# One fixed block per expert, overflow in 64-row units, and a first block picked on chip, in the second mixture of a two-layer vision tower

**Trace summary.** How to read it: one execution, slowest core, us unless ns; L and a number is a source line. 1 busy time by engine, 2 the same in 40 slices (tenths; PEclk the granted TensorE clock), 3 DMA queues, 4 the chain that set the end, 5 groups by cost and what they waited for, 6 DMA issues and landing times.

```text
span 417.9 us, 6533 instructions
## 1 busy us (share of the span) xinstructions
PE 398.2 (95%) x2217; PEld 269.5 (64%) x2218; DVE 174.4 (42%) x477; ACT 94.9 (23%) x218; POOL 118.2 (28%) x108
## 2 busy tenths in 40 slices
PE   8998999999999999999889999997999999999984
PEld 5556776778656556556656666753677777777762
DVE  0468876353211211211373885675222332232242
ACT  1042333350121111112132653220111111111110
POOL 0074202322002233321146850214023422332220
PEclk9999999999999999999999999999999999999999
DMA  8799926800071113511295495871111221121114
GB/s 259 225 425 427 430 81 231 331 2 27 25 298 27 25 25 77 198 34 20 48 386 178 131 402 230 312 230 26 27 27 25 30 45 25 27 40 36 27 19 127
DMA packets 19727, 58.10 MB, mean 139 GB/s; under 512 B 3867, under 2 KB 14764, under 8 KB 17388
## 3 DMA queue, kind: packets, MB, share of 16 engines
q1 hardware_dynamic: 15276, 51.33, 33.0%
q0 software_dynamic: 4416, 6.29, 9.0%
HBM read 50.86 MB, written 6.76 MB: 138 GB/s over the span
## 4 chain that ended last, share of the span: by engine, by line
PE 64%; DMA 13%; issue 12%; DVE 6%; ACT 2%; SPq 1%; POOL 1%; POOLq 0%; DVEq 0%
PE psum L745 14%; PE psum L771 9%; DMA out<-phase_buffers,add_index 7%; PE psum L617 5%; PE psum L711 4%; PE psum L696 4%; PE psum L822 4%; DMA sums<-phase_buffers,add_index 4%; PE psum L486 3%; PE psum L544 3%; PE psum L561 3%; PE psum L759 2%; PE psum L599 2%; PE psum L639 2%; PE psum L527 1%
## 5 line engine op out<-in xcount | busy, mean ns | idle before, releaser
L745 PE MATMUL psum<-expert_slots,row_buffers 128*128 x304 | 109.4, 498 | 0.5 <-ACT row_buffers L953 0.5
L771 PE MATMUL psum<-expert_slots,phase_buffers 128*128 x328 | 75.0, 380 | 2.1 <-DVE phase_buffers L1267 2.1
L745 PEld LDWEIGHTS psum<-expert_slots,row_buffers 128*128 128x128 f32 x304 | 55.1, 190 | 30.9 <-issue 11.1
L771 PEld LDWEIGHTS psum<-expert_slots,phase_buffers 128*128 128x128 f32 x328 | 60.4, 190 | 9.8 <-issue 2.6
L960 ACT ACTIVATE phase_buffers<-psum 128x352 f32<-128x352 f32 (+1 forms) x48 | 25.0, 520 | 166.0 <-PE psum L745 93.2
L1286 DVE TENSOR_SCALAR phase_buffers<-psum,slot_weights 128x256 f32<-128x256 f32 x24 | 11.6, 484 | 77.8 <-PE psum L774 51.2
L411 POOL DMA_INDIRECT out<-phase_buffers,add_index x13 | 20.7, 1590 | 78.0 <-DVE phase_buffers L1286 78.0
L1260 DVE TENSOR_TENSOR phase_buffers<-phase_buffers,psum 128x352 f32<-128x352 f32 x28 | 14.6, 521 | 57.7 <-ACT phase_buffers L960 57.7
L1267 DVE COPY phase_buffers<-psum 128x512 f32<-128x512 f32 (+1 forms) x48 | 27.1, 607 | 25.2 <-PE psum L759 25.2
L403 POOL DMA_INDIRECT row_buffers<-normalized,gather_index x26 | 25.9, 997 | 36.2 <-issue 15.5
L381 POOL TENSOR_TENSOR expert_slots<-phase_buffers,consts 128x576 f32<-128x576 f32 x24 | 29.1, 1233 | 22.2 <-PE psum L561 17.0
(11 more groups left out here) (159 smaller groups left out, 451.6 us busy)
## 6 DMA issues: line engine op xcount, KB each, us to landing
expert_slots<-in_experts SPq DMA_DIRECT2D x9, 2176.0 KB, 10.1
expert_slots<-in_experts SPq DMA_DIRECT2D x9, 2048.0 KB, 17.9
expert_slots<-in_patches SPq DMA_DIRECT2D x6, 288.0 KB, 4.5
phase_buffers<-values SPq DMA_DIRECT2D x12, 144.0 KB
normalized<-xln SPq DMA_DIRECT2D x8, 128.0 KB, 8.7
out<-h SPq DMA_DIRECT2D x8, 128.0 KB, 4.6
expert_slots<-in_tok_w SPq DMA_DIRECT2D x6, 128.0 KB, 4.8
attn_bias<-in_attn_bias SPq DMA_DIRECT2D x2, 288.0 KB, 3.3
```

Of the source, the lines that this page charges most:

```text
L745: last = mm(PS[:, bank, 0:seg], xbT[par][:, c, :], W[:, bass.ds(off, seg)], start=(c == 0), stop=(L == 1 and c == 1))
L771: last = mm(y, actT[:, f * P:(f + 1) * P], W[:, bass.ds(e * SLOT + base + f * D, D)], start=(f == 0), stop=(L == 1 and f == FCH[L] - 1))
```

**Old kernel.**

| | before |
|---|---|
| time, median of 3 runs (lowest to highest) | 420.22 us (419.91 to 421.31) |
| the profiled execution: its time, its span | 419.69 us, 417.9 us |
| TensorE busy (matmul) | 398.2 us, 95% |
| VectorE, GpSimd, ScalarE busy | 174.4, 118.2, 94.9 us |
| granted clock of TensorE | full in all 40 slices of the page |
| matmuls of the up-projections, both mixtures (L745) | 304 instructions, 109.4 us |
| matmuls of the down-projections, both mixtures (L771) | 328 instructions, 75.0 us |
| adds of the second mixture to memory (L411) | 13; with the last block, 14 blocks |

**Computes.**

```python
scores = jax.nn.sigmoid((x_flat @ gate.T + bias).astype(jnp.float32))      # (576, 9)
top_scores, selected = jax.lax.top_k(scores, 2)
top_scores = top_scores / (jnp.sum(top_scores, axis=-1, keepdims=True) + EPS)
cw = jnp.einsum('tk,tke->te', top_scores, jax.nn.one_hot(selected, 9))
for e in range(9):                      # hidden width 704
    h = jax.nn.silu(x_flat @ ew1[e].T) * (x_flat @ ew3[e].T)
    out = out + cw[:, e:e + 1] * (h @ ew2[e].T)
```

**Change tried.** In the second mixture every expert gets exactly one block of 128 rows, blocks 0 to 8. Rows beyond an expert's first 128 go to units of 64 rows, each unit for one expert, and two units share a block. The output rows 0 to 63 and 64 to 127 of such a block are computed by separate matmuls, with the weights of two experts that are loaded again from memory into a ring of eight of the nine weight slots, each after the slot's own expert is done. The rows of block 0 are no longer gathered from memory: one-hot matrices built from the ranks pick them from the normalized tokens by ten products on chip. The first block's work is put between the steps of the routing, the fillers that kept TensorE busy there are taken out, and the steps of the second mixture on TensorE are unrolled, with fixed weight slots in place of the register. VectorE builds eight in place of six of the ten one-hot tiles of the places.

```diff
+UNIT = 64
+BLOCKS = ((2 * TOK + EXPERTS[0] * (P - 1)) // P, EXPERTS[1] + -(-UNITS // 2))
+RING = 4
-DVE_COLS = 6
+DVE_COLS = (6, 8)
...
+        def load_unit(eng, u, loaded):
+            e = eng.value_load(be_i[0:1, u:u + 1], min_val=0, max_val=8)
+            eng.dma_start(slot(ring_slot(u), 0, SLOT), a["experts1"][bass.ds(e, 1), :, :].rearrange("o p n -> (o p) n")
+                          ).then_inc(loaded, 16)
...
 def _(sp):
+            sp.wait_ge(s_slots[1], 1)
+            for u in range(2 * RING):
+                sp.wait_ge(s_down[1], u + 1)
+                load_unit(sp, u, in_unit[u // 2])
...
 def _(pe):
+            def pick_first_rows():
+                for t in range(NT):
+                    n = ROWS[t]
+                    pe.wait_ge(s_hot, 3 + t)
+                    for c in range(2):
+                        last = mm(PS[:, PICK_BANK[c], 0:P], xln[0:n, t, c * P:(c + 1) * P], hot0[0:n, t, :],
+                                  start=(t == 0), stop=(t == NT - 1))
+                last.then_inc(s_xtr[1], 1)
...
+                    if b < EXPERTS[1]:
+                        return [(slice(0, P), b * SLOT, 0)]
+                    u = 2 * (b - EXPERTS[1])
+                    return [(slice(0, UNIT), ring_slot(u) * SLOT, 0), (slice(UNIT, P), ring_slot(u + 1) * SLOT, 0)]
...
 def up(b, par, k, s, e, between=None):
-                            last = mm(PS[:, bank, 0:seg], xbT[par][:, c, :], W[:, bass.ds(off, seg)],
-                                      start=(c == 0), stop=(L == 1 and c == 1))
+                            for rows, at, _ in e:
+                                off = at + part * 2 * HID[L] + c * HID[L] + s * seg
+                                last = mm(PS[rows, bank, 0:seg], xbT[par][:, c, rows], W[:, bass.ds(off, seg)],
+                                          start=(c == 0), stop=(L == 1 and c == 1))
...
+                        if between and part == 0:
+                            between(1, 0)
...
 def down(b, par, k, e):
+                        for rows, at, _ in e:
+                            last = mm(y[rows, :], actT[:, f * P + rows.start:f * P + rows.stop],
+                                      W[:, bass.ds(at + base + f * D, D)],
+                                      start=(f == 0), stop=(L == 1 and f == FCH[L] - 1))
...
+                def second():
+                    act_turn(0, 0, 0)
+                    down(0, 0, 0, expert_of(0))
+                    rows_turn(1, 1, 1, 1)
+                    turn_places(1, 1)
+                    e1 = expert_of(1)
+                    up(1, 1, 1, 0, e1)
+                    up(1, 1, 1, 1, e1)
+                    rows_turn(1, 2, 0, 2)
...
-                    up(0, 0, 0, 1, e0)
-
-                block_steps(L, pe, first, step)
+                    up(0, 0, 0, 1, e0, turn_places if L else None)
+
+                block_steps(L, pe, first, step, unrolled=(L == 1))
...
-            keep_busy(24, 3)
-            turn_places(1, 0)
-            keep_busy(16, 3)
-            turn_places(1, 1)
             experts(1)
...
 def route(L, hidden=None, turned=None):
+                if L == 1:
+                    near = rt[:, 340:345]
+                    link(STT(near, rank[:, :, 0], -float(P), mask_b[:, 0:NT, 0], ALU.add, ALU.mult))
+                    for t in range(NT):
+                        TS(hot0[:, t, :], const("iota"), near[:, t:t + 1], None, ALU.is_equal).then_inc(s_hot, 1)
...
+                    link(TT(shift, start, const("away"), ALU.add))
+                    TT(place, rank, const("home").unsqueeze(1).broadcast_to([P, NT, E]), ALU.add)
+                    link(STT(moved, rank, float(P), shift.unsqueeze(1).broadcast_to([P, NT, E]), ALU.is_ge, ALU.mult))
+                    link(TT(place, place, moved, ALU.add))
...
 TS(token[:, 0:nb_], tok, const("dump"), None, ALU.add).then_inc(s_hot, 1)
-                weights()
+                if L == 0:
+                    weights()
+                else:
+                    hidden(0, 0, 0, 0)
+                    hidden(0, 0, 0, 1)
+                    turned(0, 0, 0, 0)
+                    turned(0, 0, 0, 1)
+                weight_parts()
```

More of the change, by code:

```diff
@@ L36 @@
 SCORE_DEPTH = (1, 2)
-HOTS = ((1, 2), (3, 4))
+PICK_BANK = (4, 5)
+FOUND_BANK = ((6, 6), (6, 5))
+HOTS = ((1, 2), (8, 9))
 QK_BANK = (0, 1, 2, 3, 4, 5, 7, 4)
@@ L48 @@
 SEG = (512, 352)
-BLOCKS = tuple((2 * TOK + e * (P - 1)) // P for e in EXPERTS)
+UNIT = 64
+UNITS = max(min(n * -(-(TOK - P) // UNIT), (2 * TOK + n * (UNIT - 1 - P)) // UNIT) for n in range(1, EXPERTS[1] + 1))
+BLOCKS = ((2 * TOK + EXPERTS[0] * (P - 1)) // P, EXPERTS[1] + -(-UNITS // 2))
+RING = 4
 ALWAYS = -(-2 * TOK // P)
@@ L65 @@
                   ("dump", 1), ("ids", 9), ("ids99", 9), ("blk", 18), ("edge", 18),
-                  ("iota", P), ("vals", 2 * NT * VALS), ("minus_dump", 1)):
+                  ("iota", P), ("vals", 2 * NT * VALS), ("minus_dump", 1), ("home", 9), ("away", 9)):
     CONST[_name] = (_at, _n)
@@ L228, in block_steps @@
             turns = (ALWAYS - 3) // 2
-            with eng.Fori(1, turns + 1) as i:
-                step(i * 2, 0, 2)
-                step(i * 2 + 1, 1, 3)
+            if unrolled:
+                for b in range(2, 2 * turns + 2):
+                    step(b, b % 2, b)
+            else:
+                with eng.Fori(1, turns + 1) as i:
+                    step(i * 2, 0, 2)
+                    step(i * 2 + 1, 1, 3)
             for b in range(2 * turns + 2, ALWAYS - 1):
@@ L390, in onehots @@
                     g.wait_ge(s_xn[0], 16 * NT)
-                for j in range(DVE_COLS, 2 * NT):
+                for j in range(DVE_COLS[L], 2 * NT):
                     last = nc.gpsimd.tensor_scalar(onehot[L][:, j, :], const("iota"), rt[:, 440 + j:441 + j], None,
@@ L421, in move_blocks @@
                 g.wait_ge(s_acc[L], 16 * NT)
+                for b in range(ALWAYS - 2):
+                    gather(b + 3)
+                    add(b)
                 g.wait_ge(s_slots[L], 1)
@@ L433, in rest @@
                     with g.If_cmp(used, b + 1, 'IS_GT'):
-                        if b + 3 < BLOCKS[L]:
+                        if b + 3 - L < BLOCKS[L]:
                             with g.If_cmp(used, b + 2, 'IS_GT'):
-                                gather(b + 3)
+                                if b + 3 < BLOCKS[L]:
+                                    gather(b + 3)
+                                if L == 1 and b + 2 - EXPERTS[1] >= RING:
+                                    x = b + 2 - EXPERTS[1]
+                                    g.wait_ge(s_down[1], b + 3 - RING)
+                                    if x > RING:
+                                        g.wait_ge(in_more, 32 * (x - RING))
+                                    load_unit(g, 2 * x, in_more)
+                                    load_unit(g, 2 * x + 1, in_more)
                         add(b)
@@ L715, in rows_turn @@
             def rows_turn(L, b, par, k):
-                pe.wait_ge(s_xb[L][par], (b // 2 + 1) * 16 if isinstance(b, int) else (b - par) * 8 + 16)
+                more = 0 if L == 1 and par == 0 else 16
+                pe.wait_ge(s_xb[L][par], b // 2 * 16 + more if isinstance(b, int) else (b - par) * 8 + more)
                 if k >= 1:
@@ L732, in expert_of, with up @@
                 def expert_of(b):
-                    return pe.value_load(be_i[0:1, bass.ds(b, 1)], min_val=0, max_val=8)
-                def up(b, par, k, s, e):
+                    if L == 0:
+                        e = pe.value_load(be_i[0:1, bass.ds(b, 1)], min_val=0, max_val=8)
+                        return [(slice(0, P), e * SLOT, e * 2 * SLOT)]
+                    if b < EXPERTS[1]:
+                        return [(slice(0, P), b * SLOT, 0)]
+                    u = 2 * (b - EXPERTS[1])
+                    return [(slice(0, UNIT), ring_slot(u) * SLOT, 0), (slice(UNIT, P), ring_slot(u + 1) * SLOT, 0)]
+                def up(b, par, k, s, e, between=None):
+                    if L == 1 and s == 0 and b == 7:
+                        pe.wait_ge(in_last[1], 32)
+                    if L == 1 and s == 0 and b >= EXPERTS[1]:
+                        x = b - EXPERTS[1]
+                        if x < RING:
+                            pe.wait_ge(in_unit[x], 64)
+                        else:
+                            pe.wait_ge(in_more, 32 * (x - RING + 1))
                     pe.wait_ge(s_xtev[L], b + 1)
@@ L770, in down @@
                     for f in range(FCH[L]):
[L771 to L772 removed]
+                        for rows, at, _ in e:
+                            last = mm(y[rows, :], actT[:, f * P + rows.start:f * P + rows.stop],
+                                      W[:, bass.ds(at + base + f * D, D)],
+                                      start=(f == 0), stop=(L == 1 and f == FCH[L] - 1))
                     if L == 0:
[L774 removed]
```

(64 more changed lines are left out.)

67 lines of the change are left out of this document (42 added, 25 removed).

**Outcome.** The kernel now needs 5.1% less time.

| | before | after |
|---|---|---|
| time, median of 4 runs each (lowest to highest) | 420.34 us (419.91 to 421.31) | 398.81 us (398.64 to 400.22) |
| ratio after to before, 95% interval | | 0.949 (0.947 to 0.952): 5.1% faster |
| the profiled execution: its time, its span | 419.69, 417.9 us | 398.91, 397.2 us |
| blocks of the second mixture | 14 | 12, of which 3 hold two experts |

What follows compares the result with a forecast made beforehand. The prediction took TensorE to set the time in the second mixture. From 420.2 us it took off 16.4 and 6.5 and added 3, giving 400.3, and with some contention said 401.0 us, range 394.5 to 410.0.

Steps and rivals of the forecast that it cites:

- TensorE sets the time: Steady loop of the second mixture: matmuls follow each other without a gap, one block takes 8.2 us.
- two blocks fall away: Second mixture: five or six units make three overflow blocks, so 12 blocks in place of 14, 16.4 us less.
- a fourth overflow block: Second mixture: one overflow block beyond the three assumed would alone make the time about 410 us.
- Pairs run side by side: Overflow blocks: paired 64-row matmuls overlap, as in attention scores, where eight took 1.17 us and four full ones 1.24 us.
- slow case: Overflow blocks: paired matmuls run one after the other, 7.3 us more a block, and four are needed: 434.5 us; slower 0.05.
- The start gains 6.5 us: Start of the second mixture: first up-projection at about 280, third block at 299 in place of 305.7, 6.5 us gained.
- A paired block costs 1 us more: Overflow blocks: 64-column weight loads, 310 ns a pair, outlast a 216 ns matmul, adding about 1 us a block.
- Reloading goes under the steps: Second mixture: loading the overflow experts' weights again is hidden under the steps; the sum gives it no time.
- the sum: Whole kernel: 420.2 - 16.4 - 6.5 + 3 = 400.3 us, before some loss to contention.
- 3 us for the paired blocks: Overflow blocks: about 1 us more for each of three, 3 us added in all.
- 0.7 us for contention: Whole kernel: some loss to contention, 0.7 us, taking the forecast from 400.3 to 401.0 us.

**Why the prediction was right, and where its terms were off.**

The main cause: the second mixture runs 12 blocks in place of 14, and a block with two experts costs TensorE hardly more than one with a single expert, since two matmuls of 64 output rows in different output partitions run side by side. With overflow blocks of one expert again, and all else as changed, the kernel took 413.5 us; with two experts a block it takes 398.8 us, so this part is worth 14.7 us of the 21.5 us (13.0 us between the profiled executions). With both halves of a block written to the same partitions, half an up-projection took 4.95 us in place of 2.6, and the kernel 418.2 us: without the overlap almost the whole gain is gone. The rest, about 7 us, is the earlier start of the second mixture, 6.6 us from the ranks to the third block. The pick carries it: with block 0's rows gathered from memory again, that stretch took 30.3 us where it took 28.8 us before the change and 22.2 us with the pick.

Point by point:

- **TensorE sets the time, 8.2 us a block; two blocks fall away, 16.4 us.** Right. The trace shows 12 blocks, three of them with two experts, and plain steps of 8.2 us as before. The count was a guess from bounds (five extra blocks mean five to ten units); nothing in the profile before fixed it, so that it came out is partly luck. The router of the reference, run on its own inputs, gives the five fullest experts 130, 135, 137, 145 and 256 rows, which is six units; a seventh would have meant a fourth overflow block, with which the forecast put the kernel at about 410 us.
- **Pairs run side by side.** Right. It was read from the attention scores, eight matmuls into two partition ranges in 1.17 us, and it carried the forecast. The forecast's slow case had the pairs one after the other and 7.3 us more a block; with both halves written to the same partitions the kernel took 418.2 us, and a step with two experts 16.16 us in place of 8.85, which is that price. The Trainium skill, "TensorEngine Tiling (Array Packing)", section Key Properties, says that tiles of the array can load weights and multiply in parallel; the 16 matmuls in 2.59 us agree.
- **The start gains 6.5 us, less than its 12 us lead.** Right: 6.6 us from the ranks to the third block in the trace, and block 0's and block 1's work fell within 1 to 2 us of the forecast places. With block 0 gathered again the kernel took 407.7 us, 8.9 us more, and TensorE waited for that gather. That stretch grew by 8.2 us (most of the rest is scatter ahead of it), so the pick is worth more than the net gain of the start. Of block 0's lead, 11.7 us in the trace, 5.0 us is lost again because block 1's up-projection no longer runs into block 0.
- **A paired block costs 1 us more, since weight loads of 155 ns bind.** The size was near (0.6 us), the cause was wrong. The 24 loads of a paired down-projection took 2.36 us, 98 ns each, and its pace was 2.64 us against 2.59 us. The 0.6 us is four pauses of about 0.15 us, one at each change between 64-row and 128-row matmuls: 2.52 us and 0.80 us from start to start where the plain step has 2.37 and 0.66. With overflow blocks of one expert these pauses were gone. The Trainium skill, "TensorEngine Tiling (Array Packing)", section Key Properties, says that a change of tiling mode drains TensorE, without a price; the pauses at these changes agree with it and give one. The 155 ns came from a row of four loads with idle time ahead of them, and was no rate.
- **Reloading goes under the steps.** Right. Without the loads the kernel took 398.2 us against 398.8 us, intervals that overlap, though adds landed in 3.8 us in place of 6.9 us, and the nine steps from the third block to the last took 75.26 us with and without them. The margin is smaller than GpSimd's idle time suggests: while the loads ran, seven adds waited 4.2 to 6.9 us for the add before them to land; without the loads each waited only for VectorE's result.
- **The tail was not in the sum.** It cost 1.5 us. TensorE paused 1.56 us ahead of the last block's turn (0.47 us before), 0.6 us more is the third paired block's own, and the clock granted to the last down-projection was 0.62, so it took 4.50 us in place of 2.81; about 1.7 us came back behind it, where the kernel before had waited for the sums from memory. What the slower clock costs in the end is not settled: an execution of the changed kernel at a mean granted clock of 1.000 took 398.64 us and two at 0.995 took 398.71 and 398.91, while without the loads of weights, at full clock, the tail took 21.8 us in place of 23.5. The cause of the pause is open: no wait is shown, and it lies where the program branches to the copy of the last step. With overflow blocks of one expert it was 0.04 us, and 0.29 us where the down-projection ahead of it took 4.59 us. The Trainium skill, "Runtime: NRT & Kernel Launch", section Instruction fetch mechanics, says that a taken branch out of the fetched window must load its target first; no run here separates this.

The forecast of 401.0 us was 2.2 us above the measured 398.8 us. It set 3 us for the paired blocks where the trace shows 1.3 us (two steps in 17.65 us in place of 16.4; the third lies in the tail), and 0.7 us for contention that was not needed, against 1.5 us lost in the tail: 0.9 us together. The rest is scatter: the ranks ended 0.6 us earlier, and the profiled execution before took 419.7 us where the sum starts from 420.2.

**What to carry to other kernels.**

When a stage is bound by TensorE and its blocks are padded to 128 rows, count the blocks that the padding makes: two half-filled blocks of different weights can share one if their halves write different output partitions, and then cost about one block (here 8.8 us in place of 8.2) as long as matmuls of the two halves alternate in the queue. Look for a place in the same trace where small matmuls already alternate between partition ranges, and read the pace from start to start; it tells whether they overlap before anything is built. A lead at the start of a pipeline is worth only what the next block can follow, so measure from the last common point to the first steady step.

**What the runs showed of the hardware.**

- Order matters less than expected for matmuls that run side by side: with four matmul instructions of one half in a row, 16 still took 2.64 us; with twelve in a row, 24 took 4.59 us in place of 2.81, and only eight of them started in pairs; in the same partitions, 5.39 us.
- A change between 64-row and 128-row matmuls cost about 0.15 us each way (0.10 us between a 128-row down-projection and a 64-row up-projection: 2.69 us from start to start in place of 2.59), whether or not the 64-row ones overlapped (0.80 us from the turn to the next up-projection in both cases, 0.66 us with 128 rows throughout).
- Two pauses of 1.56 and 0.90 us, with 0.84 us of matmuls between them, were followed by a granted clock of 0.62 in the last down-projection, and so were pauses of 1.41 and 0.89 us in the run with block 0's rows gathered from memory; with 1.28 and 0.90 us, in the run without the loads of weights, it stayed at full speed, and 24 matmuls took 2.81 us. The pauses alone do not decide it: ahead of block 0's down-projection they were 1.19 and 0.90 us both in the changed kernel, where the clock stayed full and 12 matmuls took 2.86 us, and in the run with the two halves of a block issued one after the other, where it was 0.63 and they took 4.45 us.
- Loads of weights of 2,176 KB each beside gathers and adds raised the time to landing from 2.9 to 5.5 us and from 3.8 to 6.9 us.
